# Decoder kernel: x loaded ahead of the first weight, tiles 0 and 1 split ahead of tiles 2 and 3, and first stacks and context keys inside the last projections

### What does this kernel compute?

```python
x = layernorm(x + x @ (W0 * block_mask(M0)).T)                  # masked linear
x = layernorm(x + fake_quant(x) @ fake_quant(ctx))              # quantised product
x = layernorm(x + where(query_sel & row_sel, x @ Wf.T + b, 0))  # clustered rows
q, k, v = split(x @ w_attn + b_attn)                            # 32 heads of 16
p = softmax(q @ k.T * SCALE + slopes * rel, causal)
x = layernorm(x + (p @ v) @ w_proj + b_proj)
q = rmsnorm(x @ Wq.T); k = rmsnorm(ctx @ Wk.T); v = ctx @ Wv.T  # 32 heads of 128, 8 kv heads
x = layernorm(x + softmax(q @ k.T * scale + mask) @ v @ Wo.T)
x = layernorm(x + x @ Wb.T + bb + lora_experts(x))
```

### Which lines change?

The queue's order becomes: mask in two halves, constants, x tiles 0 and 1, first weight, x tiles 2 and 3, scalars, context; the block sums of the mask run in two halves too. ScalarE copies the transposed tile 2 ahead of the context's scaling and tile 3 ahead of the centring of row tile 0. VectorE writes the low parts of tiles 0 and 1 before it selects tiles 2 and 3. The last tile's projections come in the order queries, keys, values (before: values, queries, keys). The first stacks get buffers of their own (`sq0`, `sk0`) and are made as soon as the last queries and keys are out; TensorE transposes them ahead of the first scores, with all of context half 0 and the first part of half 1 between them, and leaves these products out of steps 0 to 3. The last tile's value remainder is taken later by GpSimd, and the waits for it and for the value weights move to their first uses.

```diff
@@ sync
-            sp.dma_start(m0[:], m0T.rearrange("(c p) n -> p c n", p=P)).then_inc(d_m0, 16)
+            for n in range(2):
+                sp.dma_start(m0[:, 2 * n:2 * n + 2, :], m0_c[:, 2 * n:2 * n + 2, :]).then_inc(d_m0[n], 16)
             sp.dma_start(cst[:], const).then_inc(d_cst, 16)
+            sp.dma_start(xr[:, 0:2, :], x_t[:, 0:2, :]).then_inc(d_x[0], 16)
+            for n in range(2):
+                sp.dma_start(w0raw[:, 2 * n:2 * n + 2, :], w0_c[:, 2 * n:2 * n + 2, :]).then_inc(d_w0[n], 16)
+            sp.dma_start(xr[:, 2:4, :], x_t[:, 2:4, :]).then_inc(d_x[1], 16)
             sp.dma_start(scal[:, 0:4], qs.partition_broadcast(P)).then_inc(d_sc, 16)
-            for n in range(2):
-                sp.dma_start(w0raw[:, 2 * n:2 * n + 2, :], w0T.rearrange("(c p) n -> p c n", p=P)[:, 2 * n:2 * n + 2, :])\
-                    .then_inc(d_w0[n], 16)
-            for n in range(2):
-                sp.dma_start(xr[:, 2 * n:2 * n + 2, :], x.rearrange("(t p) n -> p t n", p=P)[:, 2 * n:2 * n + 2, :])\
-                    .then_inc(d_x[n], 16)
@@ gpsimd
-            for t in range(T):
+            for t in range(T - 1):
+                value_rest(t)
                 for c in WV_CHUNKS[t]:
                     values_weights_low(c)
...
+            pool.wait_ge(qkv_out, 3 * T - 2)
+            stack_queries(0)
+            pool.wait_ge(qkv_out, 3 * T - 1)
+            stack_keys(0)
             pool.wait_ge(qkv_out, 3 * T)
-            stack(0)
             for keys in kzb:
                 pool.memset(keys.bitcast(F32), 0.0).then_inc(key_zeros, 1)
             head_bias(0, 0)
+            value_rest(T - 1)
             head_bias(1, 1)
-            pool.wait_ge(b0_full, 2)
             stack(1)
@@ scalar
             x_copy(0)
             x_copy(1)
+            x_copy(2)
             act.wait_ge(scal_ready, 1)
             context_scaled(0)
-            x_copy(2)
             rows_scaled(0)
+            x_copy(3)
             rows_centred(0)
-            x_copy(3)
             context_scaled(1)
...
-            for t in range(T):
+            for t in range(T - 1):
                 if t + 2 < T:
                     xt_high_parts(2 * T + t + 2)
                 value_parts(t)
...
             copy_stack(0, 0, 0)
+            value_parts(T - 1)
             act.wait_ge(key_zeros, 3)
             copy_stack(1, 1, 0)
@@ vector
                 if pair[0]:
                     dense_row(3)
+                    xt_low_parts(2 * T)
+                    xt_low_parts(2 * T + 1)
                 for t in pair:
                     selected(t)
...
                 if pair[0] == 0:
                     dense_row(2)
-                else:
-                    xt_low_parts(2 * T)
-                    xt_low_parts(2 * T + 1)
...
+            for t in range(T - 1):
+                value_row(t, 3 * t + 1)
+                query_row(t, 3 * t + 2)
+                value_remainder(t)
+                key_row(t, 3 * t + 3)
                 if t + 2 < T:
                     xt_low_parts(2 * T + t + 2)
+            query_row(T - 1, 3 * T - 2)
+            key_row(T - 1, 3 * T - 1)
+            value_row(T - 1, 3 * T)
+            value_remainder(T - 1)
+
-            dve.wait_ge(v_low, T)
@@ tensor
-                    if t >= 2:
+                    if t == T - 1:
+                        pe.wait_ge(qkv_out, 3 * (t - 1))
+                    elif t >= 2:
                         pe.wait_ge(qkv_out, 3 * (t - 2) + k + 1)
-                    m = QKV_ORDER[k]
+                    m = k if t == T - 1 else QKV_ORDER[k]
...
-            pe.wait_ge(qkv_out, 3 * T)
+            pe.wait_ge(qkv_out, 3 * T - 1)
             pe.wait_ge(xt_ready, 3 * T)
             pe.wait_ge(wk_split, C)
-            pe.wait_ge(wv_split, C)
-            pe.wait_ge(v_low, T)
...
+                if first:
+                    transpose_stack(0, 0, 0)
+                    context_half(0, range(C))
+                    transpose_stack(0, 1, 1)
+                    pe.wait_ge(qkv_out, 3 * T)
+                    context_half(1, (0, 1))
                 for u in range(8):
...
                     scores(u)
-                    context_half(u // 2, (2, 3) if u % 2 else (0, 1))
+                    if not first or u >= 4:
+                        context_half(u // 2, (2, 3) if u % 2 else (0, 1))
+                    elif u == 0:
+                        context_half(1, (2, 3))
...
-            transpose_stack(0, 0, 0)
-            transpose_stack(0, 1, 1)
             pe_body(0, 0, first=True)
```

More of the change, by code:

```diff
@@ L161, in decoder_kernel @@
         kzb = [x1("kzb0", [P, T, P], F32R)[:], at("kzb1", [P, T, P], F32R, base + KEEP + 65536 - 2048)[:]]
+        sq0 = at("sq0", [P, T, 2, 4, D1], F32R, base + KEEP + 3 * P * 4)
+        sk0 = at("sk0", [P, T, 2, 4, D1], F32R, base + KEEP + (B * S2 + 3 * P) * 4)
         zsum, zinv = nrm[:, 8:24], nrm[:, 24:32]
@@ L232, in decoder_kernel @@
         d_x = [sem(f"d_x{n}") for n in range(2)]
-        d_cst, d_m0, d_sc, d_wf, d_cen, d_asg, d_fb = (
-            sem("d_" + n) for n in "cst m0 sc wf cen asg fb".split())
+        d_m0 = [sem(f"d_m0{n}") for n in range(2)]
+        d_cst, d_sc, d_wf, d_cen, d_asg, d_fb = (
+            sem("d_" + n) for n in "cst sc wf cen asg fb".split())
         d_out = sem("d_out")
@@ L360, in _ @@
         def _(sp):
-            sp.dma_start(m0[:], m0T.rearrange("(c p) n -> p c n", p=P)).then_inc(d_m0, 16)
+            m0_c = m0T.rearrange("(c p) n -> p c n", p=P)
+            w0_c = w0T.rearrange("(c p) n -> p c n", p=P)
+            x_t = x.rearrange("(t p) n -> p t n", p=P)
+            for n in range(2):
+                sp.dma_start(m0[:, 2 * n:2 * n + 2, :], m0_c[:, 2 * n:2 * n + 2, :]).then_inc(d_m0[n], 16)
             sp.dma_start(cst[:], const).then_inc(d_cst, 16)
+            sp.dma_start(xr[:, 0:2, :], x_t[:, 0:2, :]).then_inc(d_x[0], 16)
+            for n in range(2):
+                sp.dma_start(w0raw[:, 2 * n:2 * n + 2, :], w0_c[:, 2 * n:2 * n + 2, :]).then_inc(d_w0[n], 16)
+            sp.dma_start(xr[:, 2:4, :], x_t[:, 2:4, :]).then_inc(d_x[1], 16)
             sp.dma_start(scal[:, 0:4], qs.partition_broadcast(P)).then_inc(d_sc, 16)
-            for n in range(2):
-                sp.dma_start(w0raw[:, 2 * n:2 * n + 2, :], w0T.rearrange("(c p) n -> p c n", p=P)[:, 2 * n:2 * n + 2, :])\
-                    .then_inc(d_w0[n], 16)
-            for n in range(2):
-                sp.dma_start(xr[:, 2 * n:2 * n + 2, :], x.rearrange("(t p) n -> p t n", p=P)[:, 2 * n:2 * n + 2, :])\
-                    .then_inc(d_x[n], 16)
             for b in range(B):
@@ L477, in values_weights_low, with value_rest @@
                     .then_inc(wv_split, 1)
-            for t in range(T):
+            def value_rest(t):
                 part = v3[:, t * H1 * 3 * D1:(t + 1) * H1 * 3 * D1].rearrange("p (h k d) -> p h k d", k=3, d=D1)
@@ L493, in stack_queries @@
                     .rearrange("p (a d) -> p a d", d=D1).unsqueeze(2).broadcast_to(pair_shape)
-                q4 = sq[:].rearrange("p t h k d -> p (t h) k d")
+                q4 = (sq0 if isinstance(n, int) and n == 0 else sq)[:].rearrange("p t h k d -> p (t h) k d")
                 pool.tensor_copy(q4[:, :, 0:2, :], src_q).then_inc(pstack, 1)
@@ L503, in stack_keys @@
                     .rearrange("p (a d) -> p a d", d=D1).unsqueeze(2).broadcast_to(pair_shape)
-                k4 = sk[:].rearrange("p t h k d -> p (t h) k d")
+                k4 = (sk0 if isinstance(n, int) and n == 0 else sk)[:].rearrange("p t h k d -> p (t h) k d")
                 pool.tensor_copy(k4[:, :, 0:4:2, :], src_k).then_inc(pstack, 1)
@@ L752, in value_parts @@
                 part = v3[:, t * H1 * 3 * D1:(t + 1) * H1 * 3 * D1].rearrange("p (h k d) -> p h k d", k=3, d=D1)
-                act.wait_ge(qkv_out, 3 * t + 1)
+                act.wait_ge(qkv_out, 3 * t + (3 if t == T - 1 else 1))
                 act.activation(part[:, :, 0, :], yb[:, 0, :].rearrange("p (h d) -> p h d", d=D1), ACT.Copy)\
@@ L805, in key_square @@
                         act.wait_ge(k_sum, i * 2 + h)
+                    else:
+                        act.wait_ge(v_low, T)
                     act.activation(yb[:, 1, :], bank[6 + h][:], ACT.Square).then_inc(k_square, 1)
@@ L1055, in row_free @@
                     dve.wait_ge(ln_done, n * T + t - 1)
-            dve.wait_ge(d_m0, 16)
-            dve.tensor_reduce(msum[:], m0[:].rearrange("p c (n k) -> p (c n) k", k=BLK), AX_X, ALU.add)\
-                .then_inc(mask_summed, 1)
+            blocks = C * D // BLK // 2
+            for n in range(2):
+                dve.wait_ge(d_m0[n], 16)
+                dve.tensor_reduce(msum[:, n * blocks:(n + 1) * blocks],
+                                  m0[:, 2 * n:2 * n + 2, :].rearrange("p c (n k) -> p (c n) k", k=BLK), AX_X, ALU.add)\
+                    .then_inc(mask_summed, 1)
             dve.wait_ge(mask_counts, 1)
@@ L1233, in _, with value_row, query_row, key_row @@
```

(45 more changed lines are left out.)

### What does the profiler show before the change?

One profiled execution on the slowest core, in us unless ns is written; L12 is line 12 of the kernel. 1 busy time (PEld: TensorE's weight loads), 2 busy tenths in 40 slices (PEclk: granted clock), 3 DMA queues, 4 the chain that ended last, 5 costly groups with the idle time before them and its releaser, 6 DMA issues.

```text
span 824.3 us, 14850 instructions
## 1 busy us (share of the span) xinstructions
PE 750.3 (91%) x4574; PEld 613.1 (74%) x4575; DVE 629.0 (76%) x1642; ACT 483.2 (59%) x1091; POOL 330.7 (40%) x322
## 2 busy tenths in 40 slices
PE   4885979999999978879999999999999999998876
PEld 2353867777777756658888888888888888887765
DVE  3779438888888874777978978879788787888665
ACT  2752327777777853367656666566666666656410
POOL 0166755455445432524423434245224441413331
PEclk9887989999999988889999999999999999999978
DMA  8620200000000120111101110111011101020001
GB/s 309 242 103 8 108 1 9 6 15 13 13 13 13 52 90 1 52 52 52 33 20 52 51 51 0 51 51 51 2 49 51 51 0 51 9 94 27 14 0 52
DMA packets 21828, 39.36 MB, mean 48 GB/s; under 512 B 1760, under 2 KB 6368, under 8 KB 21792
## 3 DMA queue, kind: packets, MB, share of 16 engines
q1 hardware_dynamic: 21792, 38.91, 13.8%
HBM read 37.86 MB, written 1.05 MB: 47 GB/s over the span
## 4 chain that ended last, share of the span: by engine, by line
PE 64%; DVE 17%; ACT 9%; issue 7%; DMA 1%; POOL 1%; DVEq 0%; SPq 0%; POOLq 0%; ACTq 0%
PE bank L1579 16%; PE bank L1581 16%; PE bank L1580 16%; PE bank L1901 6%; ACT rowp L799 2%; DVE ptl L1419 2%; PE bank L1602 1%; PE bank L1729 1%; DVE rowp L1305 1%; PE bank L1739 1%; ACT wqh L873 1%; PE bank L1872 1%; DMA xr<-in_x 1%; ACT px L911 1%; PE bank L1754 1%
## 5 line engine op out<-in xcount | busy, mean ns | idle before, releaser
L911 ACT ACTIVATE px<-px,small 128x512 f32<-128x512 f32 x128 | 91.5, 716 | 122.0 <-DVE small L1404 122.0
L1419 DVE TENSOR_TENSOR ptl<-bank,pth 128x512 fp32r<-128x512 f32 x128 | 82.3, 683 | 8.1 <-ACT pth L917 7.0
L578 POOL TENSOR_TENSOR wol<-stg,woh 128x512 fp32r<-128x512 f32 x32 | 40.5, 1299 | 117.9 <-ACT woh L879 117.9
L1404 DVE CUSTOM_DVE_ANT_0 px<-bank,mk 128x512 f32<-128x512 f32 x128 | 82.8, 682 | 0.9 <-PE bank L1581 0.9
L593 POOL TENSOR_TENSOR small<-small,half 128x4 f32<-128x4 f32 x32 | 36.1, 1129 | 110.8 <-DVE small L1384 110.7
L1579 PE MATMUL bank<-ptl,vh 128*128 128x256 f32 x256 | 74.8, 292 | 3.4 <-issue 1.9
L799 ACT ACTIVATE rowp<-rowp,nrm 128x128 f32<-128x128 f32 (+1 forms) x128 | 57.1, 447 | 34.9 <-DVE nrm L1305 34.2
L1901 PE MATMUL bank<-cst,px 128*128 128x128 f32 x512 | 70.3, 278 | 2.2 <-DVE px L1413 2.1
L1580 PE MATMUL bank<-pth,vl 128*128 128x256 f32 x256 | 72.2, 282 | 0.0
L1581 PE MATMUL bank<-pth,vh 128*128 128x256 f32 x256 | 72.2, 282 | 0.0
L917 ACT ACTIVATE pth<-bank 128x512 fp32r<-128x512 f32 x128 | 69.5, 597 | 2.3 <-PE bank L1901 1.4
(11 more groups left out here) (259 smaller groups left out, 2220.6 us busy)
## 6 DMA issues: line engine op xcount, KB each, us to landing
stg<-in_wqT SPq DMA_DIRECT2D x8, 1024.0 KB, 5.5
stg<-in_woT SPq DMA_DIRECT2D x8, 1024.0 KB, 5.3
waraw<-in_waT SPq DMA_DIRECT2D x1, 3072.0 KB, 15.4
ctxn<-in_ctx SPq DMA_DIRECT2D x2, 1024.0 KB, 13.2
ctr<-in_ctxT SPq DMA_DIRECT2D x8, 256.0 KB, 2.7
wkraw<-in_wkT SPq DMA_DIRECT2D x1, 2048.0 KB, 7.7
wvraw<-in_wvT SPq DMA_DIRECT2D x1, 2048.0 KB, 8.0
m<-in_m0T SPq DMA_DIRECT2D x1, 1024.0 KB, 5.4
```

What stands on the lines that cost most here:

```text
L578: pool.tensor_tensor(wol[:, j, :], stg[:, j, :], woh[:, j, :].bitcast(F32), ALU.subtract)\
L911: act.activation(px[k][:], px[k][:], ACT.Exp, scale=-1.0, bias=xmx[:, k:k + 1], accum_out=xz[:, k:k + 1]).then_inc(s_exp, 1)
L1404: dve.tensor_tensor_reduce(px[k][:], bank[at_bank + q][:], mk[:, q, :], -1.0, 3e38, ALU.add, ALU.min, xmx[:, k:k + 1]).then_inc(s_max, 1)
L1419: dve.tensor_tensor(ptl[:, :, cols], bank[2 + q][:].rearrange("p (k q) -> p k q", q=P), pth[:, :, cols].bitcast(F32), ALU.subtract).then_i ...
```

### What were the times without the change?

| | us |
|---|---|
| time, median of 3 | 826.06 |
| time of the profiled execution | 826.11 |
| its span | 824.3 |
| TensorE busy | 750.3 (91%) |
| VectorE busy | 629.0 (76%) |
| ScalarE busy | 483.2 (59%) |
| GpSimd busy | 330.7 (40%) |
| TensorE busy from 0 to 12.9 us | 0.70 |
| TensorE busy from 68.6 to 78.0 us | 1.31 of 9.40, granted clock 0.63 |
| TensorE busy from 114.0 to 120.4 us | 1.97 of 6.40, granted clock 0.88 |

### What did the forecast say?

The prediction took three stretches before 140 us, each a wait of TensorE or the chain behind it, to set the time: start 3.5, projections 6.8, into attention 4.0, together 14.3 us, so 811.8 us, range 807.5 to 816.

### Did it help?

Change in run time: -1.5%.

The changed kernel took 813.77 us (median of 4 runs, 811.21 to 814.65) against 826.15 us before (825.86 to 826.66): ratio 0.9847, 95% interval 0.9822 to 0.9872, or 12.4 us less. The profiled execution took 813.61 us, its span is 811.8 us. Executions of the changed kernel lie 3.4 us apart, those of the kernel before 0.8 us.

What follows compares the result with a forecast made beforehand.

Steps and rivals of the forecast that it cites:

- the split of tiles 0 and 1 ahead of the selection of tiles 2 and 3: Projections: with tile 0's split following the row at 69.89, the product starts near 71.2 instead of 78.00; 6.8 us.
- The feared give-back in the projections: Projections and first heads: reordered queues make TensorE idle and run at half clock, giving back all, 828 us; slower 0.03.
- x ahead of the first weight: Start: first product about 4.5 us earlier, rows that started at 22.51 near 19.0; counted at 3.5 us.
- this scaling would start at 16.87 us as before: Start, ScalarE: the context still lands near 16.87 and takes 2.10 us to scale, so 3.5 us are counted, not 4.5.
- Stacks and context keys inside the last projections: Into attention: stacks beside the value projection, 18 context-key products filling the wait for the copies; 4 us at the fifth scores.
- The start of the scores: Into attention: first scores, at 119.93 before, start at best 0.8 us earlier.
- run at the pace of the softmax: First four heads: they carry less TensorE work and run at the softmax's pace; within the 4 us at the fifth scores.
- what is saved early carries through to the end: Later stages: they only start earlier, with no fixed deadline in the trace, so the summed 14.3 us should carry through.

### Why was the prediction right?

The prediction was 811.8 us, 807.5 to 816; measured were 813.77 us, 12.4 less than the 826.15 before, where 14.3 were summed.

- **Main cause: the split of tiles 0 and 1 ahead of the selection of tiles 2 and 3.** It was counted at 6.8 us, and that is what the traces show: TensorE's wait before the first projection fell from 7.32 to 0.54 us. With the split alone put back the wait was 7.33 us again and the kernel took 819.83 us, 6.1 more. The reasoning held in each step: tile 0 had long been transposed, its products had their weights, and the later norms of tiles 2 and 3 (75.66 us in the trace after, ahead of the end of tile 0's products at 79) held nobody up. The feared give-back in the projections didn't come: TensorE ran through them without a gap at the full clock, after the same slow 3 us at their start as before.
- **x ahead of the first weight was counted at 3.5 us and gave 2.25 in the trace, 2.6 in time** (with the old order of the loads the kernel took 816.41 us). The mechanism was right: TensorE began 3.7 us earlier (4.5 were said), and the scaling of the context on ScalarE then set the pace, as forecast. The mis-sized step is that this scaling would start at 16.87 us as before: it started at 18.26. ScalarE's copy of the transposed tile 2 now stands ahead of it and waits until the first product is done (the copy ran from 17.00 to 17.60), and in this execution the context landed later still, at 18.2 us. With the scalars' small load, which lies ahead of the context in the queue, moved to another queue, the context landed at 16.1 us, but its scaling waited for the copy until 17.11, and the time was the same, 813.15 us.
- **Stacks and context keys inside the last projections were counted at 4 us and gave 3.1 at the fifth scores (the fifth step of the attention heads), of which 2.0 were left at the sixth.** With this part put back the sixth scores came 2.2 us later behind the projections and the kernel took 816.88 us, 3.1 more. The start of the scores was as forecast (0.7 us gained, 0.8 said). What failed is the assumption that steps with less TensorE work run at the pace of the softmax and cost nothing: TensorE idled 1.93 us in them, its clock fell to 0.50 of full speed, that is to the lower of its two levels, and the six value products behind them took 0.43 instead of 0.23 us each, 1.2 us in all. With the last six key products moved into that gap the clock fell earlier and was back at 1.00 for the value products; the sixth scores came 3.81 us behind the fifth instead of 4.70, 1.24 us earlier in all, and the kernel took 808.31 us. The Trainium skill, TensorE: Matmul & The Clock Gate, section "Part 1: The HAM clock gate", says that "the default state is throttled, and activity releases the throttle"; the trace agrees, with 1.00 before the gap, 0.55 and 0.50 after it, and 0.94 from 123 to 127 us, when TensorE had been working without a pause.
- **Not summed: the clock in later, unchanged stages.** The prediction took it that what is saved early carries through to the end. By 11.4 us the changed kernel was ahead at the last attention scores of the fourth layer, by 12.5 at the end, although these later stages have the same instructions: the clock fell a moment later behind these scores (1.00 in the first 6 us, where it was 0.84 before). So 1.1 of the 12.5 us belong to no step that was summed, and in so far the total came close by luck. In the kernel with the key products moved the clock in such stages made 4.3 of the 5.6 us by which its traced execution is shorter than the change's (1.35 after the heads, 2.9 in the last layer). Why the clock there falls for a shorter time in some kernels is open: with the same products and a start some 0.7 us later the executions ranged from 807.79 to 812.4 us.

The three parts, undone one at a time, cost 6.1, 2.6 and 3.1 us, 11.8 together; the change as a whole is worth 12.4. These differences of medians carry the clock of unchanged stages, which in single traced executions made up to 4 us, so the nearness of the two sums proves little. In the traces of before and after the parts are 6.8, 2.25 and 2.0 us, 11.1 at the sixth scores.

### What carries over to other kernels?

When one engine serves two consumers in turn, look at which of them the busiest engine waits for next: two operations of 0.7 us, moved ahead of some 7 us of work that nobody was waiting for, were worth more than the new loads and the restructured stacks together (6.8 against 2.25 and 2.0 us in the traces). A copy put ahead of other work on an engine brings its own wait with it; see where that wait ends before moving it. Work taken out of a stage to fill an earlier wait should leave the stage without a gap, or the clock may take part of the gain back, as it did here with six products at 0.43 instead of 0.23 us. Before a difference of a few microseconds is put down to an edit, compare the granted clock in the stages that the edit left alone.

### What did the runs show of the hardware that was not expected?

- The granted clock decides several microseconds in stages that a change doesn't touch: from the last exponentials of the sixth layer to the end it is 56.4 us in the changed kernel and 53.5 in the one with the key products moved, with the same instructions. In two neighbouring stretches of 4 us there the clock was 0.62 and 0.50 in the first, 0.93 and 0.64 in the second.
- The same VectorE operation takes very different times beside GpSimd. The value remainder of 512 columns, with both inputs in SBUF, took 2.81 us while GpSimd split the value weights, and 0.69 at 106.87, when it did not:

```profile
95.72 2.81 DVE L1273 TENSOR_TENSOR yb<-yb,v 128x512 f32<-128x512 f32 x1 [1.00 <-POOL v L487]
...
106.87 0.69 DVE L1273 TENSOR_TENSOR yb<-yb,v 128x512 f32<-128x512 f32 x1 [0.95 <-ACT v L763]
```

```profile
95.57 2.40 POOL L481 TENSOR_TENSOR wvl<-wvraw,wvh 128x1024 fp32r<-128x1024 f32 x1
```

The Trainium skill, GPSIMD Engine Reference, section "1. Specifications", states that GpSimd shares its SBUF interfaces with VectorE, with contention when a VectorE instruction has two SBUF inputs; the trace agrees, 2.81 against 0.69 us. In the changed kernel it cost nothing, as TensorE had no gap in the projections; with the stacks put back after the last projections, where they wait behind this operation, it took 1.86 us, and the stacks began 0.75 us later behind the projections than in the kernel before.

- Two executions with the same loads in the same order had the context landed at 16.9 and at 18.2 us.
